# Moving the value product of an attention step ahead of the fourth score

## The chip, the cores and the metric

The kernel runs on one core of one Trainium2 chip. The metric is device time in microseconds (us) of one execution; three runs of the kernel before gave a median of 1087.22 us (1086.87 to 1089.32).

## What is computed

Two layers work on 2048 tokens of 256 features. Layer 0 is a modulated layer norm, attention over all 2048 tokens with 16 heads of 16 features, and a mixture of 8 experts (two of them per token) beside a shared expert. Layer 1 is a linear attention and a projection with binarized weights. The change lies in the attention of layer 0:

```python
q, k, v = (h @ Wq + bq), (h @ Wk + bk), (h @ Wv + bv)      # 16 heads of 16
scores = einsum('bnhd,bmhd->bnmh', q, k) / sqrt(16)
att = softmax(scores, axis=2)                              # over all 2048 keys
x = x + ga * (einsum('bnmh,bmhd->bnhd', att, v) + h)
```

## The kernel before, in words

**Tiling.** Attention is cut into 16 units, numbered u = 0 to 15: 4 chunks of 512 queries by 4 groups of 4 heads. A unit has 16 steps, t = 0 to 15, one for each tile of 128 keys. In a step TensorE computes, for each of the 4 heads, the scores of 128 keys against 512 queries into one PSUM bank (`score`, L658). ScalarE turns each into its exponential in SBUF (`prob`, L1142). TensorE then multiplies the four exponentials with the values, one column strip of the array for each head, and adds up over the 16 steps in PSUM bank 7 (`weigh`, L686). Here S0 to S3 are the four scores of a step, E0 to E3 their exponentials, and W the value product. The W issued in step t is that of step t-1; the W of a unit's last step is issued in step 0 of the next unit.

**Maxima.** The exponentials need the maximum of each query over all keys, and that is found a unit ahead. In each step TensorE also computes two pairs of 512-column score matmuls (`maxima`, L634; here M0 and M1), in banks 0 and 1 for M0 and 2 and 3 for M1, and VectorE reduces each pair (L1428). A step's maxima belong to a position 5 further on (`LEAD = 5`), so that the maxima of unit u+1 are complete in step 10 of unit u. VectorE then negates and transposes them (L1432, L1439), GpSimd splits them in two f16 halves (`split_max`, L1991 to L1994), and SyncE writes them with 16 small DMAs as two more rows of the query operand (`store_max`, L383). TensorE waits for these (`nm_in`) before the first score of the next unit. Unit 14 computes maxima in its steps 0 to 10 only, unit 15 none.

**The array's rows.** S0 and S2 use rows 0 to 49 of the array, S1 and S3 rows 64 to 113; each M pair has one matmul in either half. W uses all 128 rows.

**What sets the order.** Everything is a written-out queue for each engine, with semaphores between them. TensorE's queue in a step is S0, M0, S1, S2, M1, S3, W. With three score banks (4, 5, 6), each score waits for the exponential of the score three before it (`p_s`): S0 for E1 of the step before, S1 for E2, S2 for E3, and S3 for E0 of its own step. In a unit's first step S0 waits for E3 of the unit before instead, and S1 and S2 wait for nothing more. M0 and M1 wait for the reduction of the same banks one step before. W waits for E3 of the step that it weighs, and in step 1 also until VectorE has transposed the finished output of the unit before out of bank 7 (`o_s`, L1448), since it begins a new sum there. On ScalarE, E0 waits for S0 and for the W of two steps before (`pv_s`, L1141); E1 to E3 wait for their score alone. ScalarE and VectorE run units 1 to 13 as a hardware loop, with thresholds from registers, and units 0, 14 and 15 written out; TensorE's queue is written out throughout. Unit 15 has a fourth score bank, and transposes and router products for layer 0's experts stand behind W in some of its steps (`beside`).

**Around it.** GpSimd also adds residuals during units 0 and 1 and prepares the experts' down weights during unit 14; SyncE loads those (`load_down`) once the maxima of unit 14 have landed.

The order of a step, as it is written:

```python
score(0)
next_maxima(0)
score(1)
score(2)
next_maxima(1)
score(3)
weigh_before()
if beside:
    beside(t)
```

Of the kernel before, what the change touches and what calls it, by code (L numbers as in the profile page):

```python
# [23 lines left out]
G = 4  # L24
NG = H // G
NU = NC * NG
MT = T // P
# [42 lines left out]
def build(nc, x_in, wq, bq, wk, bk, wv, bv, routerT, gate_w, up_w, down_w, sg_w, sg_b, su_w, su_b,  # L70
# [18 lines left out]
    with ctx:  # L89
# [160 lines left out]
        def sem(name):  # L250
            names[name] = ctx.enter_context(nc.semaphore(name))
            return names[name]
# [19 lines left out]
        sc_ps, p_s, pv_s, o_s = sem("sc_ps"), sem("p_s"), sem("pv_s"), sem("o_s")  # L272
# [259 lines left out]
        def _(pe):  # L532
# [94 lines left out]
            def maxima(g, i, p, n):  # L627

                if not isinstance(n, int) or n >= 2:
                    pe.wait_ge(mx_read, n - 1)  # L630
                a, j, m = i // (2 * TPC), i // 2 % TPC, 2 * (i % 2) + p
                for b in range(2):
                    rows = slice(HALF * b, HALF * b + KR)
                    last = nc.tensor.matmul(ps[:, 2 * p + b, :], qst[rows, g, a, P * j:P * (j + 1)],  # L634
                                            kst[rows, GP * g + a, CH * m:CH * (m + 1)], start=True, stop=True)
                last.then_inc(mx_ps, 1)

            def unit(u, g, ahead, first=False, beside=None, banks=(4, 5, 6)):

                pe.wait_ge(nm_in, (u + 1) * (16 * MAX_LOADS))  # L640
                for t in range(MT):
                    run = (t + LEAD < MI and ahead >= 1) or (t + LEAD >= MI and ahead >= 2)
                    nxt = t + LEAD < MI
                    i = (t + LEAD) % MI
                    v, vg = (u + 1, (g + 1) % NG) if nxt else (u + 2, (g + 2) % NG)
                    if run and i == 0:
                        pe.wait_ge(q_in, (u + 3) * (16 * LOADS))
                    pairs = v * (2 * MI) + 2 * i

                    def score(k):  # L650
                        n = G * t + k
                        bank = banks[n % len(banks)]
                        if n >= len(banks):
                            pe.wait_ge(p_s, u * (G * MT) + n - len(banks) + 1)
                        elif n == 0 and not first:
                            pe.wait_ge(p_s, u * (G * MT))
                        rows = slice(HALF * (k % 2), HALF * (k % 2) + KR + NM)
                        nc.tensor.matmul(ps[:, bank, :], kst[rows, GP * g + k // 2, P * t:P * (t + 1)],  # L658
                                         qst[rows, g, k // 2, :], start=True, stop=True).then_inc(sc_ps, 1)

                    def next_maxima(p):
                        if run:
                            maxima(vg, i, p, pairs + p)

                    def weigh_before():
                        if t == 0 and not first:
                            weigh((g - 1) % NG, MT - 1)
                        if t >= 1:
                            pe.wait_ge(p_s, u * (G * MT) + G * t)
                            if t == 1 and not first:  # L670
                                pe.wait_ge(o_s, u)
                            weigh(g, t - 1)

                    score(0)
                    next_maxima(0)
                    score(1)
                    score(2)
                    next_maxima(1)
                    score(3)
                    weigh_before()  # L680
                    if beside:
                        beside(t)

            def weigh(g, t):
                for k in range(G):
                    last = nc.tensor.matmul(ps[VW * k:VW * (k + 1), 7, :], vp[:, g, t, k, :], prob[:, t % 2, k, :],  # L686
                                            start=t == 0, stop=t == MT - 1)
                last.then_inc(pv_s, 1)
# [25 lines left out]
            pe.wait_ge(q32_s, len(ITEMS) - EASY)  # L714
            pe.wait_ge(kst_in[2], 32 * LOADS)
            unit(0, 0, 2, first=True)

            for u in range(1, NU - 3):
                unit(u, u % NG, 2)
# [15 lines left out]
            def logits(c, bank, col):  # L735
# [13 lines left out]
                last.then_inc(lg_ps, 1)  # L749

            unit(NU - 3, 1, 2)

            def beside_last_but_one(t):
# [1507 lines left out]
```

## Time and profile before

| | |
|---|---|
| median of three runs | 1087.22 us (1086.87 to 1089.32) |
| time of the profiled execution | 1088.5 us |
| its span, first to last instruction | 1086.6 us |
| mean granted TensorE clock | 0.94 of full speed |
| busy: TensorE, VectorE, ScalarE, GpSimd | 938.6, 857.4, 649.5, 296.8 us |
| the 16 attention units | about 108.6 to 797.6 us of the span |

A timeline row is: start in us, length in us, engine and line, operation, tensors and shapes, how many instructions it covers, and in brackets the idle time before it with what ended it. PE is TensorE, PEld its weight loads, DVE VectorE, ACT ScalarE, POOL GpSimd, and SPq SyncE's DMA issues. In a merged row the length runs from the first start to the last end. Ends of matmuls are modelled, so distances between starts are the safer reading.

### The profile page before, as it was taken

The numbers are of one execution on the slowest core, as the hardware profiler recorded it, in microseconds if no ns is written. First come the engines' busy times: TensorE is split into PE (matmuls) and PEld (weight loads), VectorE is DVE, ScalarE is ACT, GpSimd is POOL, SyncE is SP. The second block draws the span as 40 slices with busy tenths as digits, with TensorE's granted clock in tenths as the row PEclk, the third lists the DMA queues.
The fourth block names the chain that finished last, engine by engine and source line by source line (L and its number), as shares of the span: only waits on it lengthen the run. The fifth ranks groups of instructions, "written<-read, shape, count | busy, mean of one in ns | idle before, by whom it ended". The sixth has DMA issues, their size and how long they took to land.

```text
span 1086.6 us, 18006 instructions
## 1 busy us (share of the span) xinstructions
PE 938.6 (86%) x5696; PEld 392.0 (36%) x5696; DVE 857.4 (79%) x1204; ACT 649.5 (60%) x1300; POOL 296.8 (27%) x351
## 2 busy tenths in 40 slices
PE   4987989999899999989899998995969989797766
PEld 3442212222222222222222222222337778696545
DVE  6599989889999989999899998973537755646665
ACT  0222868778778778778787787784634334353112
POOL 2052993001001311000000100084336620314463
PEclk9999889999999999999999999997888989898888
DMA  6480000024110110101101001210001253243221
GB/s 175 116 131 30 18 9 6 13 63 118 31 28 6 31 27 8 30 15 21 29 5 33 28 5 32 56 14 1 5 6 59 78 165 101 91 132 102 64 68 58
DMA packets 90461, 54.55 MB, mean 50 GB/s; under 512 B 49334, under 2 KB 86038, under 8 KB 90390
## 3 DMA queue, kind: packets, MB, share of 16 engines
q1 hardware_dynamic: 82806, 43.52, 15.9%
q0 software_dynamic: 3072, 8.39, 2.5%
q10 hardware_dynamic: 4512, 1.67, 0.7%
q8 instruction: 47, 0.77, 0.3%
q14 instruction: 24, 0.20, 0.1%
HBM read 28.63 MB, written 22.54 MB: 47 GB/s over the span
## 4 chain that ended last, share of the span: by engine, by line
PE 43%; SPq 13%; DVE 12%; issue 11%; POOL 8%; ACT 7%; DMA 4%; ACTq 1%; DVEq 0%; POOLq 0%
PE ps L686 12%; SPq L383 12%; PE ps L658 10%; ACT prob L1142 6%; PE ps L881 4%; DVE mxp L1428 3%; PE ps L634 3%; PE ps L907 2%; DMA qst<-nmp 2%; PE ps L569 2%; PE ps L783 1%; PE ps L966 1%; DMA yg<-y_slots,slots 1%; PE ps L580 1%; DVE x L1741 1%
## 5 line engine op out<-in xcount | busy, mean ns | idle before, releaser
L1428 DVE TENSOR_REDUCE mxp<-ps 128x2 f32<-128x1024 f32 x512 | 599.3, 1217 | 48.1 <-PE ps L634 32.7
L1142 ACT ACTIVATE prob<-ps 128x512 f32<-128x512 f32 x1024 | 528.2, 604 | 157.8 <-PE ps L658 157.8
L658 PE MATMUL ps<-qst,kst 50*128 50x512 f16 x1024 | 310.5, 395 | 58.0 <-DMA qst<-nmp 34.2
L686 PE MATMUL ps<-prob,vp 128*32 128x512 f32 x2048 | 282.1, 624 | 0.0
L634 PE MATMUL ps<-kst,qst 48*128 48x512 f16 x1024 | 264.6, 394 | 12.3 <-DVE mxp L1428 11.5
L658 PEld LDWEIGHTS ps<-qst,kst 50*128 50x128 f16 x1024 | 77.1, 95 | 387.1 <-ACT prob L1142 295.7
L634 PEld LDWEIGHTS ps<-kst,qst 48*128 48x128 f16 x1024 | 54.2, 94 | 99.8 <-DVE mxp L1428 86.8
L2029 POOL TENSOR_TENSOR att_u<-o_x,rec 128x256 f32<-128x256 f32 x16 | 9.9, 619 | 239.6 <-DVE rec L1452 239.3
L1991 POOL TENSOR_SCALAR nms<-nmT 128x32 f32<-128x32 f32 x16 | 4.8, 300 | 221.7 <-DVE nmT L1439 204.6
L686 PEld LDWEIGHTS ps<-prob,vp 128*32 128x32 f32 x2048 | 40.8, 109 | 64.4 <-issue 59.0
L1685 DVE TENSOR_TENSOR hdt<-ps,sgt 128x176 f32<-128x176 f32 x46 | 15.6, 338 | 48.3 <-ACT sgt L1206 45.9
L2189 POOL DMA_INDIRECT yg<-y_slots,slots x32 | 32.1, 1002 | 52.0 <-DMA y_slots<-ysb 30.5
L1206 ACT ACTIVATE sgt<-ps 128x176 f32<-128x176 f32 x46 | 14.6, 317 | 49.4 <-PE ps L881 49.4
L881 PE MATMUL ps<-gu_hi,th 128*128 x92 | 36.0, 392 | 1.8 <-issue 1.1
L895 PE MATMUL ps<-ident,hdt 128*88 128x128 f32 x92 | 18.9, 289 | 18.0 <-DVE hl L1689 18.0
L1314 DVE TENSOR_SCALAR xh<-x,mv,rs 128x256 f32<-128x256 f32 x56 | 21.0, 437 | 16.9 <-POOL rs L1944 13.6
L907 PE MATMUL ps<-d_hi,hh 88*128 x92 | 31.4, 341 | 2.4 <-issue 2.4
L2159 POOL DMA_INDIRECT x_slots<-h_tmA,slots x24 | 26.8, 1116 | 18.4 <-DVE slots L1571 11.5
L881 PE MATMUL ps<-gu_lo,th 128*128 x92 | 31.3, 340 | 0.0
L881 PE MATMUL ps<-gu_hi,tl 128*128 x92 | 31.0, 337 | 0.0
L1212 ACT ACTIVATE hh<-ps 88x256 fp32r<-88x256 f32 x46 | 17.5, 381 | 19.7 <-PE ps L895 19.4
L1219 ACT ACTIVATE ysb<-ps 128x256 f32<-128x256 f32 x46 | 17.6, 384 | 18.6 <-PE ps L907 18.6
(271 smaller groups left out, 1155.7 us busy)
## 6 DMA issues: line engine op xcount, KB each, us to landing
xg<-x_slots SPq DMA_DIRECT2D x46, 128.0 KB, 2.1
y_slots<-ysb SPq DMA_DIRECT2D x46, 128.0 KB, 1.7
x_slots<-zero SPq DMA_DIRECT2D x10, 512.0 KB, 3.0
qst<-nmp SPq DMA_DIRECT2D x248, 0.5 KB
att_t<-att_u SPq DMA_DIRECT2D x248, 8.0 KB, 1.8
qst<-q_parts SPq DMA_DIRECT2D x96, 32.0 KB, 1.9
kst<-k_parts SPq DMA_DIRECT2D x24, 128.0 KB, 6.0
x<-x SPq DMA_DIRECT2D x4, 512.0 KB, 9.2
```

The costliest lines, as they stand in the source:

```text
L383: sp.dma_start(rows[:, :, QD * q:QD * (q + 1)], nmp[at_:at_ + MI // 2, m, :]).then_inc(nm_in, 16)
L569: last = nc.tensor.matmul(ps[:, 4 + n % 2, :], w[:, k, P * ft:P * (ft + 1)], hT[:, k, CH * c:CH * (c + 1)], start=k == 0, stop=k == KT - 1)
L634: last = nc.tensor.matmul(ps[:, 2 * p + b, :], qst[rows, g, a, P * j:P * (j + 1)], kst[rows, GP * g + a, CH * m:CH * (m + 1)], start=True, ...
L658: nc.tensor.matmul(ps[:, bank, :], kst[rows, GP * g + k // 2, P * t:P * (t + 1)], qst[rows, g, k // 2, :], start=True, stop=True).then_inc ...
L686: last = nc.tensor.matmul(ps[VW * k:VW * (k + 1), 7, :], vp[:, g, t, k, :], prob[:, t % 2, k, :], start=t == 0, stop=t == MT - 1)
L881: last = nc.tensor.matmul(ps[:, 2 + i % 2, 0:2 * I], a[:, i % 2, k, :], b[:].rearrange("p e k n i -> p (e k n i)")[:, bass.ds(e * GW + k * ...
L907: last = nc.tensor.matmul(ps[:, 6, 0:D], a[:, i % 2, n, :], b[:].rearrange("p e n d -> p (e n d)")[:, bass.ds(e * (2 * D) + n * D, D)], st ...
L1142: nc.scalar.activation(prob[:, t % 2, k, :], ps[:, banks[(G * t + k) % len(banks)], :], ACT.Exp, scale=exp_scale).then_inc(p_s, 1)
L1314: nc.vector.tensor_scalar(dst, x_cols(t), mean, rs, ALU.subtract, ALU.mult).then_inc(xh_s, 1)
L1428: nc.vector.tensor_reduce(own, ps[:, 2 * p:2 * p + 2, :], AX.X, ALU.max).then_inc(mx_read, 1)
L2159: nc.gpsimd.indirect_dma_start(x_slots[part], bass.IndirectOffsetOnAxis(ap=slots[:, PARTS[part][0] + t, k:k + 1], axis=0), h_tm[part][:, t ...
L2189: nc.gpsimd.indirect_dma_start(yg[:, m % 4, :], None, y_slots[part], bass.IndirectOffsetOnAxis(ap=slots[:, TPC * d + j, k:k + 1], axis=0)) ...
```

## The change

`weigh_before()` moves from behind the fourth score to between the second maxima and the fourth score. A wait is added for step 0 of a unit: the value product of the unit before now states its own wait for that unit's last exponential.

```diff
                     def weigh_before():
                         if t == 0 and not first:
+                            pe.wait_ge(p_s, u * (G * MT))
                             weigh((g - 1) % NG, MT - 1)
                         if t >= 1:
                             pe.wait_ge(p_s, u * (G * MT) + G * t)
...
                     score(1)
                     score(2)
                     next_maxima(1)
+                    weigh_before()
                     score(3)
-                    weigh_before()
                     if beside:
                         beside(t)
```

## Rows read from the trace of the kernel before

**Rows 1.** The page's first part: engine, busy us, share of the span, instructions.

```profile
PE 938.6 (86%) x5696; PEld 392.0 (36%) x5696; DVE 857.4 (79%) x1204; ACT 649.5 (60%) x1300; POOL 296.8 (27%) x351
```

**Rows 2.** Who waited for whom, 160 to 700 us: total us, times, longest.

```profile
PEld ps L658 <- ACT prob L1142: 246.1, 382, 1.7
ACT prob L1142 <- PE ps L658: 112.5, 208, 2.3
PEld ps L658 <- DMA qst<-nmp: 31.7, 13, 2.7
```

**Rows 3.** The chain of waits, 409 to 418 us: start, length, what.

```profile
411.29 0.99 PE ps L686 x8
412.28 0.33 PE ps L658
...
412.64 0.04 ACTq L1141
...
413.38 0.39 PE ps L658
```

**Rows 4.** Timeline, 410 to 418 us, TensorE (M1, S3, W, S0) and ScalarE.

```profile
410.42 0.39 PE L634 MATMUL ps<-kst,qst 48*128 48x512 f16 x2
410.90 0.39 PE L658 MATMUL ps<-qst,kst 50*128 50x512 f16 x1
411.22 1.06 PE L686 MATMUL ps<-prob,vp 128*32 128x512 f32 x8
412.22 0.39 PE L658 MATMUL ps<-qst,kst 50*128 50x512 f16 x1
...
410.25 2.06 ACT L1142 ACTIVATE prob<-ps 128x512 f32<-128x512 f32 x4 [0.41 <-PE ps L658]
412.72 2.06 ACT L1142 ACTIVATE prob<-ps 128x512 f32<-128x512 f32 x4 [0.41 <-PE ps L658]
```

**Rows 5.** Timeline in unit 14: S0, and ScalarE in two steps.

```profile
711.55 0.39 PE L658 MATMUL ps<-qst,kst 50*128 50x512 f16 x1
...
711.97 2.06 ACT L1142 ACTIVATE prob<-ps 128x512 f32<-128x512 f32 x4 [0.33 <-PE ps L658]
714.36 2.06 ACT L1142 ACTIVATE prob<-ps 128x512 f32<-128x512 f32 x4 [0.33 <-PE ps L658]
```

**Rows 6.** Timeline around a unit's start: W of step 10; S0, M1, W of step 0; VectorE.

```profile
265.38 1.06 PE L686 MATMUL ps<-prob,vp 128*32 128x512 f32 x8
...
280.27 0.39 PE L658 MATMUL ps<-qst,kst 50*128 50x512 f16 x1 [1.46 <-DMA qst<-nmp]
...
280.73 0.59 PE L634 MATMUL ps<-kst,qst 48*128 48x512 f16 x2
...
281.75 1.06 PE L686 MATMUL ps<-prob,vp 128*32 128x512 f32 x8
...
280.92 2.36 DVE L1428 TENSOR_REDUCE mxp<-ps 128x2 f32<-128x1024 f32 x2 [1.65 <-PE ps L634]
283.19 0.70 DVE L1448 STREAM_TRANSPOSE o_x<-ps 128x512 f32<-128x512 f32 x1
```

**Rows 7.** Timeline: W in step 0 of unit 1 and of unit 14.

```profile
155.22 1.93 PE L686 MATMUL ps<-prob,vp 128*32 128x512 f32 x8
...
698.23 1.07 PE L686 MATMUL ps<-prob,vp 128*32 128x512 f32 x8
```

**Rows 8.** Timeline before unit 1: GpSimd's split of the maxima, and S0.

```profile
140.52 0.30 POOL L1991 TENSOR_SCALAR nms<-nmT 128x32 f32<-128x32 f32 x1
...
153.29 0.60 PE L658 MATMUL ps<-qst,kst 50*128 50x512 f16 x1 [3.98 <-DMA qst<-nmp]
```

**Rows 9.** Timeline: S0 of unit 14, GpSimd's down weights, the scores opening unit 15.

```profile
696.84 0.39 PE L658 MATMUL ps<-qst,kst 50*128 50x512 f16 x1 [1.49 <-DMA qst<-nmp]
...
709.55 8.88 POOL L2071 TENSOR_TENSOR d_raw<-d_raw,rows 88x4096 f32<-88x4096 f32 x1 [23.84 <-DMA d_raw<-down_w]
...
746.65 1.03 PE L658 MATMUL ps<-qst,kst 50*128 50x512 f16 x4 [10.24 <-DMA qst<-nmp]
```

**Rows 10.** Window of unit 14 without maxima: length; TensorE's, PEld's, VectorE's, ScalarE's, GpSimd's busy us; clock.

```profile
724.00:734.40 10.40, 8.04 (x50) 1.84 (x49) 2.93 (x13) 9.10 (x18) 10.23 (x5) 1.00 0.11 10
```

## The prediction

> **What bounds the kernel now.** I read the busy times first, then the waits over the attention, then the chain of waits through a few steps, then the timeline of one step, and last the timeline around a unit's start. The busy times [rows 1] show TensorE at 86% and VectorE at 79%, which decides nothing. The waits [rows 2] show two engines that wait for each other: scores wait for exponentials 382 times, and exponentials for scores 208 times, which is about once per step in that window. Only two arcs of such a loop can be on the path, and the chain of waits names them [rows 3]: E0, then S3, then W, then S0 of the next step, then E0 again. VectorE's reductions are not in it: a pair takes 2.36 us [rows 6] of a step of 2.47.
>
> The starts give the loop its parts [rows 4]. E0 starts at 410.25 and S3 at 410.90: 0.65. S3 to W: 0.32. W to S0: 1.00. S0 to E0 at 412.72: 0.50. The sum is 2.47, and the distance of the two ScalarE rows is 2.47. So no other wait fits in. ScalarE idles 0.41 us in each step, behind W. In unit 14 the same loop takes 2.39, because S0 to E0 is 0.42 there [rows 5]. The 0.08 of difference is the piece of ScalarE's sequencer at L1141 and what surrounds it [rows 3], which the hardware loop needs for E0's second threshold.
>
> At a unit's start there is another limit. S0 waits for the DMAs of the maxima: 1.46 us in [rows 6], 13 times in the window [rows 2]. From W in step 10 to S0 of the next unit is 280.27 - 265.38 = 14.89 us. That stretch starts where VectorE finishes the maxima in step 10 and then doesn't depend on how long TensorE's steps are.
>
> **The change part by part.** Nothing is added but one wait, and that is already met: S0 of the same step waits for the same exponential. No DMA moves. The count of matmuls is the same.
>
> *Removed from the loop.* W no longer stands between S3 and S0. The old loop becomes E0, W's end or S3, S0, E0 and has over 1 us to spare.
>
> *The new loop.* S3 now stands behind W, W behind M1, and M1 behind S2, which waits for E3 of the step before. S3 feeds E3. So E3, S2, M1, W, S3, E3 is a closed loop of its own. Its parts:
> - E3 to S2, as E0 to S3: 0.65 [rows 4].
> - S2 to M1: the part of M1 in S2's row half has to follow it. At a unit's start four matmuls follow each other in that half (S0, M0, S2, M1). The last ends at 280.73 + 0.59 = 281.32, the first at 280.27 + 0.39 = 280.66, so one takes 0.66 / 3 = 0.22 [rows 6].
> - M1 to W, as S3 to W: 0.32. W to S3, as W to S0: 1.00 [rows 4].
> - S3 to E3: not shown directly, since before the change only E0 is late. From below 0.38, if E3, which has one wait where E0 has two, gains by it. From above 0.50, if it costs what E0 costs in the hardware loop. I take 0.42 [rows 5]: the extra of L1141 belongs to the second threshold, and E3 has none.
>
> The sum is 0.65 + 0.22 + 0.32 + 1.00 + 0.42 = 2.61, against 2.47. The order that fills TensorE's wait for E0 puts one more pass, M1, in series with W. VectorE needs 2.36, so it doesn't bind; ScalarE idles 0.6 us before E3 in place of 0.4 before E0. Every 0.01 in the step is 0.14 per unit and 1.9 us in all.
>
> *A unit's start.* After W in step 15 come S3 (1.00), E3 (0.42), then S0, which in this step waits for E3 (0.65), then three passes of 0.22 and 0.32 to W: 3.05. Measured from W in step 10, S0 would be there after 5 x 2.61 + 1.00 + 0.42 + 0.65 = 15.1 us, and the maxima land after at most 14.9. So the pause for the DMAs is gone, and late next is E3. The next W (step 1) waits until the old output is transposed. Its reductions start 0.65 after S0, the transpose 2.27 after them and takes 0.70 [rows 6]; with 0.05 for the signal W comes 3.67 after S0, so 3.67 - 0.98 = 2.69 after the W before it. S3 of step 1 now stands behind that wait; what that costs is in the 2.69.
>
> *A unit* is then 3.05 + 2.69 + 14 x 2.61 = 42.28 us. Before, 13 units took 698.23 - 155.22 = 543.01, or 41.77 each [rows 7]. That is +0.51 each and +6.6 for 13. The loss is small because the longer steps eat the pause, and with it the half-rate stretches that followed some pauses: W takes 1.93 in place of 1.06 in the first of [rows 7].
>
> *Unit 0.* Its steps become longer too, about 3 us in all. But the maxima for unit 1 come out of GpSimd's queue, which reaches them at 140.52 with no idle time before it [rows 8], and S0 waits 3.98 us for them. So S0 stays at 153.29. Its W follows after 0.98 at full clock, where it took 155.22 - 153.29 = 1.93: -0.95. If the cover were gone it would be +3.
>
> *Units 14 and 15.* W of step 0 in unit 14 is at +6.6 - 0.95 = +5.7. Its S0 is at +6.1, since S0 to W shrinks from 698.23 - 696.84 = 1.39 to 0.98 [rows 7, 9]. The maxima land some 0.25 earlier than S0, and SyncE's load of the down weights, which waits for them and not for S0, moves by +5.8. From there GpSimd's queue sets the pace up to S0 of unit 15, which waits 10.24 us [rows 9]; this hides unit 14's longer steps. In unit 15 the start is at half rate, and S3, which no longer runs beside other scores, holds up the transposes behind it by one pass, 2 x 0.22 = 0.4. The rest of unit 15 waits for GpSimd.
>
> The sum is 5.8 + 0.4 = +6.2 us. The profiled execution has a time of 1088.5 us, 1.9 over its span, so it would be at 1094.7. The median of the runs is 1.3 lower, and I forecast from the median: 1093 us.
>
> **A rule that speaks against it.** TensorE rests about 0.5 us per step between S1 and S2 in the new loop. In unit 14's steps without maxima it rests 0.47 us or so of 2.39, and the granted clock stays at 1.00, which is 2.4 GHz [rows 10]. The Trainium skill, "TensorE: Matmul & The Clock Gate", section "A second HAM failure mode: psum-queue depth-cycling", tells of a kernel with 512-column matmuls cycling through PSUM banks, whose short rests made the clock swing between its two levels. By that page this kernel would lose more than the sum says; by the rows here it loses nothing. It is the third rival.
>
> **The rivals.**
> 1. *Faster: W hides fully and VectorE's reductions become the bound.* If W really filled a wait that TensorE has anyway, a step would shrink to VectorE's pair, 2.36. A unit would be held by the maxima: 2.69 + 9 x 2.36 + 14.9 + 0.98 = 39.8, which is 2.0 less than now, 13 x -2.0 = -26: 1061 us. It decides as soon as S2 to S3 through M1 and W is under 1.3 us. For it: ScalarE's idle 0.41 does stand behind W now [rows 4]. Against: 0.22 + 0.32 + 1.00 = 1.54.
> 2. *Slower: E3 pays the hardware loop's extra.* S3 to E3 is 0.50, a step 2.69, a unit 3.13 + 2.69 + 14 x 2.69 = 43.5. That is 13 x 1.7 = 22, less 1 and plus the 0.4: about 1109 us. For it: E0 does pay it in 13 units. Against: the piece on the chain carries E0's second wait's line [rows 3].
> 3. *The clock swings.* If one step in ten ran at 1.2 GHz, W alone would add 0.87 [rows 7] to each of 21 steps, with its neighbours some 30 us: above 1110.
> 4. *The pause stays*, since the maxima too come later than I think by 1 us: +13, 1106 us.
> 5. *No change*: S3 to E3 is 0.39. The step is 2.58, and 3 x -1.9 takes back the 6.2.
>
> **How the numbers follow.** The forecast's mechanism with a step of 2.56 to 2.65 has a chance of 0.65, rival 1 of 0.08, rival 2 of 0.12, rival 3 of 0.05, rival 4 of 0.05; 0.05 stays for a change that shows nowhere. This kernel's measurement tells 0.2%, 2.2 us, from no change. Within the mechanism 0.12 falls within 0.2% (rival 5), 0.04 below and 0.49 above. So faster 0.12, same 0.17, slower 0.71. The mechanism's own range is 1086 to 1101; up to rival 2 the range is 1086 to 1109. It leaves out rivals 1 and 3 and part of the edges, under 0.2.
>
> **What would show it.** Right: the distance of the W rows inside a unit is 2.61 in place of 2.47; ScalarE's idle time stands before E3, so its rows split into threes and ones; the chain shows L658, L634, L686, L658, L1142; waits of L658 for the DMAs nearly vanish except before units 1 and 15; 13 units take some 550 us. Wrong: a step near 2.4 (rival 1) or 2.69 (rival 2), W rows of 1.9 inside units (rival 3), or DMA waits of a microsecond at units' starts (rival 4).

## The result and the profile after

The changed kernel takes 1104.54 us (median of four runs, 1099.20 to 1108.05), beside 1088.27 us (1086.87 to 1096.91) of the kernel before. The ratio is 1.014, 95% interval 1.0098 to 1.0181: slower, by 11 to 20 us. The forecast was 1093 with a range of 1086 to 1109 and a chance of 0.71 for slower. The side and the range hold; the forecast's own term, +6, is less than half of the measured difference. The changed kernel's runs lie 9 us apart, so the profiled execution (1101.15 us, span 1099.1) is one of the shorter ones; its span is 12.5 us longer than that of the kernel before.

The steps come first. This is the changed kernel's timeline of TensorE in two steps (L658 scores, L634 maxima, L687 value product), and ScalarE's rows beside it.

```profile
395.69 1.07 PE L687 MATMUL ps<-prob,vp 128*32 128x512 f32 x8
396.69 0.39 PE L658 MATMUL ps<-qst,kst 50*128 50x512 f16 x2
396.91 0.38 PE L634 MATMUL ps<-kst,qst 48*128 48x512 f16 x2
397.13 0.38 PE L658 MATMUL ps<-qst,kst 50*128 50x512 f16 x1
397.76 0.39 PE L658 MATMUL ps<-qst,kst 50*128 50x512 f16 x1 [0.25 <-ACT prob L1143]
397.77 0.60 PE L634 MATMUL ps<-kst,qst 48*128 48x512 f16 x2
398.30 1.06 PE L687 MATMUL ps<-prob,vp 128*32 128x512 f32 x8
...
397.11 2.06 ACT L1143 ACTIVATE prob<-ps 128x512 f32<-128x512 f32 x4 [0.54 <-PE ps L658]
399.72 2.06 ACT L1143 ACTIVATE prob<-ps 128x512 f32<-128x512 f32 x4 [0.54 <-PE ps L658]
```

The row at 396.69 is S3 together with S0 of the next step. E3 starts at 397.11, 0.42 after it. S2 starts at 397.76, 0.65 after E3, and is the row that waited. W follows at 398.30 (0.54, M1 between them), and S3 comes 1.00 after W. So 0.42 + 0.65 + 0.54 + 1.00 = 2.61 us, which is the distance of the two W rows and of the two ScalarE rows. In [rows 4] the wait was S3's, for E0, and the distance 2.47. ScalarE's idle time (0.54 us) now stands before E3: each row of four begins with E3 and runs on through E0, E1 and E2. The prediction's sign, rows of three and one, shows only at a unit's start.

The chain of waits through two steps names the same loop (start, length, what):

```profile
399.73 0.59 ACT prob L1143
400.32 0.05 issue
400.37 0.39 PE ps L658
400.76 0.22 PE ps L634 x2
400.97 1.00 PE ps L687 x8
401.97 0.37 PE ps L658 x2
402.34 0.59 ACT prob L1143
```

The maxima, which [rows 3] doesn't have, are now a link of 0.22, and the piece of ScalarE's sequencer at L1141 is gone from the chain.

The start of a unit, timeline of the changed kernel, TensorE, ScalarE and VectorE:

```profile
406.12 1.07 PE L687 MATMUL ps<-prob,vp 128*32 128x512 f32 x8
407.12 0.39 PE L658 MATMUL ps<-qst,kst 50*128 50x512 f16 x1
408.28 0.37 PE L658 MATMUL ps<-qst,kst 50*128 50x512 f16 x1 [0.78 <-ACT prob L1143]
...
409.24 1.06 PE L687 MATMUL ps<-prob,vp 128*32 128x512 f32 x8
...
412.05 1.07 PE L687 MATMUL ps<-prob,vp 128*32 128x512 f32 x8
...
407.54 0.60 ACT L1143 ACTIVATE prob<-ps 128x512 f32<-128x512 f32 x1 [0.55 <-PE ps L658]
...
411.19 0.70 DVE L1449 STREAM_TRANSPOSE o_x<-ps 128x512 f32<-128x512 f32 x1
```

The wait of S0 at 408.28 was ended by E3 (407.54 to 408.14), not by a DMA as in [rows 6]. The last of the maxima's DMAs landed at 407.82 by the trace, 0.3 us before E3 ended, so the margin is small. The list of waits still names these DMAs for the weight load of S0 (12.5 us in 12 waits, 160 to 700 us); lead7_new below shows that they don't hold it. W to W is 3.12 us there, and 2.81 into the next step.

Windows, columns as in [rows 10]. First the kernel before, in units 1 to 13; then the changed kernel, in units 1 to 13 and around unit 15.

```profile
160.00:700.00 540.00, 498.06 (x3319) 116.77 (x3315) 498.44 (x467) 427.74 (x829) 58.70 (x109) 0.98 0.12 28
```

```profile
160.00:700.00 540.00, 480.70 (x3262) 100.36 (x3261) 489.87 (x460) 422.02 (x816) 58.82 (x109) 1.00 0.12 27
755.00:815.00 60.00, 55.60 (x301) 20.04 (x302) 25.02 (x78) 33.93 (x66) 26.25 (x20) 0.77 0.03 3
```

With the pause gone, TensorE's clock stays at 2.4 GHz (1.00) through the units, where it was 0.98. TensorE is busy less, 480.7 for 498.1 us, and the kernel is slower. In unit 15 the mean granted clock is 0.77; in the kernel before it was 0.84 (746.6 to 797.6 us).

The milestones of the two profiled executions, from W and S0 rows. Those of before are in [rows 7] and [rows 9], but for the last W, which comes first here; the others are the changed kernel's.

```profile
796.49 1.06 PE L686 MATMUL ps<-prob,vp 128*32 128x512 f32 x8
```

```profile
154.62 1.06 PE L687 MATMUL ps<-prob,vp 128*32 128x512 f32 x8
...
706.31 1.06 PE L687 MATMUL ps<-prob,vp 128*32 128x512 f32 x8
...
755.11 1.03 PE L658 MATMUL ps<-qst,kst 50*128 50x512 f16 x3 [8.60 <-DMA qst<-nmp]
...
810.26 1.07 PE L687 MATMUL ps<-prob,vp 128*32 128x512 f32 x8
```

| | before | after | difference so far |
|---|---|---|---|
| W in step 0 of unit 1 | 155.22 | 154.62 | -0.6 |
| W in step 0 of unit 14 | 698.23 | 706.31 | +8.1 |
| S0 of unit 15 | 746.65 | 755.11 | +8.5 |
| the last W | 796.49 | 810.26 | +13.8 |
| end of the span | 1086.6 | 1099.1 | +12.5 |

### The profile page after: what moved, and what is told of

Read it like the earlier page. It is cut to its first block, busy times and chain, and to the rows that moved or that the text cites. A ratio compares the mean times of both kernels' runs of the same rounds, so it can differ in the third digit from the quotient of the medians.

```text
span 1099.1 us, 18006 instructions
## 1 busy us (share of the span) xinstructions
PE 932.9 (85%) x5696; PEld 374.0 (34%) x5696; DVE 854.4 (78%) x1204; ACT 651.8 (59%) x1300; POOL 296.4 (27%) x351
## 4 chain that ended last, share of the span: by engine, by line
PE 61%; ACT 13%; DVE 10%; POOL 5%; issue 4%; DMA 3%; SPq 3%; ACTq 1%; DVEq 0%; POOLq 0%
PE ps L687 21%; PE ps L658 16%; ACT prob L1143 12%; PE ps L634 5%; PE ps L882 3%; SPq L383 3%; PE ps L908 2%; PE ps L569 2%; PE ps L580 1%; PE ps L967 1%; PE ps L784 1%; DMA yg<-y_slots,slots 1%; DMA d_raw<-down_w 1%; PE ps L725 1%; PE ps L544 1%
## 5 line engine op out<-in xcount | busy, mean ns | idle before, releaser
L658 PE MATMUL ps<-qst,kst 50*128 50x512 f16 x1024 | 297.0, 394 | 77.3 <-ACT prob L1143 66.5
L687 PE MATMUL ps<-prob,vp 128*32 128x512 f32 x2048 | 280.4, 620 | 3.8 <-ACT prob L1143 2.0
L634 PE MATMUL ps<-kst,qst 48*128 48x512 f16 x1024 | 248.5, 386 | 9.6 <-DVE mxp L1429 9.6
L658 PEld LDWEIGHTS ps<-qst,kst 50*128 50x128 f16 x1024 | 72.4, 94 | 445.4 <-ACT prob L1143 387.2
L687 PEld LDWEIGHTS ps<-prob,vp 128*32 128x32 f32 x2048 | 41.2, 109 | 114.9 <-ACT prob L1143 102.8
L634 PEld LDWEIGHTS ps<-kst,qst 48*128 48x128 f16 x1024 | 52.8, 95 | 30.7 <-DVE mxp L1429 20.5
```

## The experiments

Where a kernel starts from the changed one its edit is shown against that; otherwise against the kernel before. Ratios are to runs of the kernel before on the same chip.

### m1_last: the second maxima behind the fourth score

```diff
                     score(2)
-                    next_maxima(1)
                     weigh_before()
                     score(3)
+                    next_maxima(1)
```

> Queue order S0, M0, S1, S2, W, S3, M1: the second maxima go behind the fourth score, W stays ahead of it. Theory (the new loop is E3, S2, M1, W, S3, E3, and M1 is in it only because it is queued between S2 and W): the step falls from 2.61 to 0.65 + 0.32 + 1.00 + 0.42 = 2.39 us. The maxima of step 10 then finish about 1.4 us later against W, so the pause for the DMAs at a unit's start comes back and a unit is about 42.2 us, nearly as long as with the change (42.44). Total 1 to 5 us below the changed kernel, so about 8 to 12 us above the kernel before. Rival (W ahead of S3 costs this by itself, through ScalarE starting again for E3): the step stays 2.6 us and the total goes above the changed kernel.

Measured: 1115.91 us, ratio 1.0245 (1.0194 to 1.0296). The profile's W rows in a unit, and ScalarE:

```profile
335.78 1.07 PE L687 MATMUL ps<-prob,vp 128*32 128x512 f32 x8
...
338.17 1.07 PE L687 MATMUL ps<-prob,vp 128*32 128x512 f32 x8
...
334.81 2.07 ACT L1143 ACTIVATE prob<-ps 128x512 f32<-128x512 f32 x4 [0.32 <-PE ps L658]
```

The step is 2.39 us, as the loop without M1 gives. So M1 is what made it 2.61, and W ahead of S3 costs the step nothing by itself. The total went the other way than expected, 11 us above the changed kernel in place of 1 to 5 below it. The late maxima bring back the pause at each unit's start, and I had priced what follows it at full clock. Between the W of step 0 in unit 1 and that in unit 14, 13 units took 43.68 us each in place of 42.2. The three that open with a W row of 1.06 or 1.07 us took 42.14 to 42.25; the other ten, with W rows of 1.24 to 1.93, took 43.08 to 46.14. The mechanism of the step holds, the time doesn't.

### m1_early: the second maxima ahead of the third score

```diff
                     score(1)
+                    next_maxima(1)
                     score(2)
-                    next_maxima(1)
                     weigh_before()
                     score(3)
```

> Queue order S0, M0, S1, M1, S2, W, S3: the second maxima go ahead of S2, so they don't follow S2's wait for E3. Theory: the step is 2.39 us as above, and the maxima are early, so a unit is about 40.6 us, against 41.77 before and 42.44 with the change. 13 units save 15 us against the kernel before; unit 15 still loses 4 to 5. Total about 1077 us, 10 below the kernel before. Rival (VectorE becomes the bound once M1 and S2 wait in one queue): the step is 2.45 or more, M1 waits for the reductions in each step, and the total stays within 0.5% of the kernel before.

Measured: 1087.89 us, ratio 0.998 (0.9937 to 1.0023). The W rows of its profile:

```profile
334.39 1.06 PE L687 MATMUL ps<-prob,vp 128*32 128x512 f32 x8
...
336.78 1.06 PE L687 MATMUL ps<-prob,vp 128*32 128x512 f32 x8
```

The step is 2.39 again, which confirms the loop a second time from the other side and rules out VectorE as its bound. But the time equals that of before, 11 us above the expectation. Against the changed kernel it is some 17 us less. The expected gain went into units' starts, where the DMAs are waited for again (a unit is 41.25 us on average in place of 40.6), and into unit 15. In the profile, an execution of 1091.6 us and the longest of the four, the W of unit 15's step 0 is 6.7 us earlier than before the change, and the last W 5.4 us later.

### pv_first: the order of two waits on ScalarE, old order on TensorE

```diff
-                        act.wait_ge(sc_ps, u * (G * MT) + G * t + k + 1)
                         if k == 0 and not (first and t < 2):
                             act.wait_ge(pv_s, u * MT + t - 1)
+                        act.wait_ge(sc_ps, u * (G * MT) + G * t + k + 1)
```

> The kernel before, with one edit on ScalarE: E0's wait for the value product of two steps before stands ahead of its wait for S0, not behind it. Theory (the 0.08 us between looped and written-out units is that second wait's threshold, computed after S0 has come): S0 to E0 falls from 0.50 to 0.42 in units 1 to 13, their step from 2.47 to 2.39, 9 steps of a unit count before the maxima's DMAs hold it, 9 x 0.08 x 13 = 9 us less: about 1078. Rival (the 0.08 us is the cost of any looped wait): the step stays 2.47 and the time does not move.

Measured: 1083.07 us (1081.23 to 1096.97), ratio 0.9963 (0.9897 to 1.003), not told apart from no change. The profiled execution is the longest of the four, 1096.97. In its profile:

```profile
334.48 1.06 PE L686 MATMUL ps<-prob,vp 128*32 128x512 f32 x8
...
336.87 1.06 PE L686 MATMUL ps<-prob,vp 128*32 128x512 f32 x8
...
335.90 2.06 ACT L1142 ACTIVATE prob<-ps 128x512 f32<-128x512 f32 x4 [0.33 <-PE ps L658]
```

The looped unit's step is 2.39 where it was 2.47, and ScalarE idles 0.33 for 0.41. So the 0.08 us is the second wait's work behind S0, as [rows 3] suggested, and E3, with one wait, is free of it. Little of it reached the total: the pause at a unit's start grows as the steps shrink. TensorE's scores wait 25.4 us for the maxima's DMAs in 160 to 700 us, where it was 19.9, and a unit takes 41.75 us on average, where it was 41.77.

### pv_first_new: the same edit in the changed kernel

> The changed kernel with E0's wait for the value product first. Theory: E0 is not in the new order's loop, so the step stays 2.61 us and the total within 2 us of the changed kernel (1100 to 1108), where the same edit took 0.08 us off the old order's step. Rival (ScalarE's threshold work delays each restart, E3's too): the step falls to 2.53 and the total by 15 us.

Measured: 1104.41 us, ratio 1.013 (1.0059 to 1.0202), as expected. W to W is 2.61 in its profile as in the changed kernel's. The same edit that shortens one order's step leaves the other's alone: E0 is in the old loop and not in the new one.

### lead7_old: the maxima two steps further ahead, old order

```diff
-LEAD = 5
+LEAD = 7
```

> The kernel before with the maxima two steps further ahead (LEAD = 7 in place of 5), nothing else. Theory (before the change a unit's length was held by the maxima's DMAs, and that pause is what hid most of the new order's loss): the pause at a unit's start vanishes, S0 of a unit follows E3 of the unit before, a unit is 2.7 + 2.4 + 2.6 + 13 x 2.474 = 39.9 us in place of 41.8, 13 units save 24 us: about 1064. TensorE's clock stays at its higher level through units 1 to 13. Rival (the pause is not the maxima's but comes from something else at a unit's start): the time stays within 0.5% of the kernel before.

Measured: 1064.40 us (1064.09 to 1065.92), ratio 0.9783 (0.9736 to 0.9829). The expected 1064 is met. The timeline of TensorE at a unit's start, and the W of the unit before's step 0:

```profile
321.32 1.07 PE L686 MATMUL ps<-prob,vp 128*32 128x512 f32 x8
...
359.70 0.37 PE L658 MATMUL ps<-qst,kst 50*128 50x512 f16 x1 [0.17 <-ACT prob L1142]
...
361.17 1.06 PE L686 MATMUL ps<-prob,vp 128*32 128x512 f32 x8
```

S0 waits for E3 and for no DMA, and a unit is 361.17 - 321.32 = 39.85 us, against a mean of 41.77 before. The window of its units has the clock at 1.00:

```profile
160.00:660.00 500.00, 473.16 (x3191) 112.80 (x3193) 477.87 (x449) 411.55 (x799) 60.30 (x108) 1.00 0.12 29
```

### lead7_new: the same in the changed kernel

> The changed kernel with LEAD = 7. Theory: there is no pause left in it, so the earlier maxima bring nothing: the step stays 2.61 and a unit 42.4 us or at most 0.1 less, the total within 3 us of the changed kernel (1098 to 1108). Beside the old order with LEAD = 7 it is then 35 to 40 us slower, more than twice the 16 us of the original pair. Rival (the new order too waits for the maxima): it gains as the old order does.

Measured: 1099.38 us (1097.92 to 1100.91), ratio 1.0104 (1.0055 to 1.0154). A unit's W rows are 42.44 us apart, as without the edit, and no score waits for the maxima's DMAs in 160 to 700 us. So the pause was the kernel before's alone, and with it removed from both the value product's new place costs 35 us (1099.38 - 1064.40) in place of 16. Of these, 13 x (42.44 - 39.85) = 34 us are in units 1 to 13. The first runs' difference was small because the old order had 13 x (41.77 - 39.85) = 25 us of pause to lose.

```profile
369.71 1.07 PE L687 MATMUL ps<-prob,vp 128*32 128x512 f32 x8
...
412.15 1.07 PE L687 MATMUL ps<-prob,vp 128*32 128x512 f32 x8
```

### old_u15: the changed kernel with the old order in unit 15

```diff
-                    weigh_before()
-                    score(3)
+                    if u < NU - 1:
+                        weigh_before()
+                        score(3)
+                    else:
+                        score(3)
+                        weigh_before()
```

> The changed kernel with the old order in unit 15 alone. The changed kernel's profile shows +8.5 us up to S0 of unit 15 and +5.3 us inside unit 15. Theory (in unit 15 the four banks let S3 start without the value product; with the new order S3 waits behind it, steps go from 1.96 to 2.07 us and at half rate S3 and the transposes behind it come up to 1.3 us later each time, which pushes the chain through GpSimd): unit 15 takes again about 50 us and the total falls 4 to 5 us below the changed kernel, about 1096. Rival (unit 15 is long because it starts later against the clock's swings, whatever its order): no gain, and times above 1105 us still occur.

Measured: 1097.85 us (1096.83 to 1102.65), ratio 1.008 (1.0038 to 1.0122). That is 6.7 us below the changed kernel by medians, on another chip's runs; the intervals of the two ratios overlap a little. S0 of unit 15 and the last W in its profile:

```profile
755.87 1.03 PE L658 MATMUL ps<-qst,kst 50*128 50x512 f16 x4 [8.38 <-DMA qst<-nmp]
...
804.28 1.07 PE L691 MATMUL ps<-prob,vp 128*32 128x512 f32 x8
```

Unit 15 starts as late as in the changed kernel (755.11) and takes 48.41 us, not 55.15. So the rival, that the late start makes it long whatever the order, falls.

### only_u15: the kernel before with the new order in unit 15

The condition above with its branches exchanged, so that only unit 15 has the new order.

> The kernel before with the new order in unit 15 alone. Theory: up to unit 15 nothing moves, and unit 15 costs by itself the 5 to 7 us that separate the changed kernel from the one with the old order there: 1093 to 1096. Rival (the loss in unit 15 needs its later start): within 2 us of the kernel before.

Measured, ten runs: 1091.56 us (1087.73 to 1103.65), ratio 1.0027 (0.999 to 1.0064). The 1093 to 1096 expected are not met: a loss of 3 us is likeliest, and none is not excluded. S0 of unit 15 and the last W in its profile, which are 51.49 us apart:

```profile
746.98 1.03 PE L658 MATMUL ps<-qst,kst 50*128 50x512 f16 x3 [10.25 <-DMA qst<-nmp]
...
798.47 1.06 PE L691 MATMUL ps<-prob,vp 128*32 128x512 f32 x8
```

### m1_early_old_u15

The edit of m1_early in units 0 to 14, the old order in unit 15.

> S0, M0, S1, M1, S2, W, S3 in units 0 to 14 and the old order in unit 15. Theory: the gain of the short step in units 0 to 14 (the profile of m1_early has W of step 0 of unit 15 at 740.9 us against 747.6 before) is no longer lost in unit 15: about 1080, 7 to 8 below the kernel before and as much below m1_early. Rival: unit 15 was not what lost it, and the time stays at 1088.

Measured, ten runs: 1084.79 us, ratio 0.9968 (0.9945 to 0.9991). It is faster than the kernel before by 0.1 to 0.6%, where 7 to 8 us were expected. Three pairs now put unit 15's part at 3.1 us (here against m1_early), 3.2 (only_u15) and 6.7 us (old_u15).

### lead7_pv: the version that beats both

LEAD = 7 and the two waits of pv_first exchanged; TensorE's order as before the change.

> The kernel before with LEAD = 7 and E0's wait for the value product ahead of its wait for S0. Theory: with the pause gone the 0.08 us per step that pv_first took off the loop is no longer given back at the units' starts. A unit is 39.9 - 13 x 0.083 = 38.8 us, 13 units save a further 14 us against lead7_old: 1050. Rival (VectorE's 2.36 us and its share of transposes become the bound at 2.39): the gain is under 5 us.

Measured: 1053.52 us (1050.10 to 1058.03), ratio 0.9662 (0.9601 to 0.9723). It is 3.4% faster than the kernel before and 11 us below lead7_old, where 14 were expected. Its unit is 38.93 us: with no pause at units' starts to give it back, the 0.08 us of a step counts.

### lead7_m1_early: the changed order at its best

LEAD = 7, the waits exchanged, S0, M0, S1, M1, S2, W, S3 in units 0 to 14.

> Queue order S0, M0, S1, M1, S2, W, S3 in units 0 to 14, the old order in unit 15, LEAD = 7, and E0's wait for the value product first. Theory: its loop is 2.39 us as the old order's is now, and its unit's start 3.1 + 2.8 is longer than the old order's 2.7 + 2.4, so a unit is about 39.6 us, 0.8 above lead7_pv: 1058 to 1062. Placing W ahead of S3 has no advantage of its own even with M1 out of the way. Rival (hiding W under the wait for E0 is worth something once nothing else binds): it is below lead7_pv.

Measured: 1064.59 us (1061.88 to 1067.62), ratio 0.9754 (0.9701 to 0.9808), 11 us above lead7_pv and a little above the 1058 to 1062 expected. Its unit:

```profile
323.11 1.06 PE L691 MATMUL ps<-prob,vp 128*32 128x512 f32 x8
...
362.96 1.07 PE L691 MATMUL ps<-prob,vp 128*32 128x512 f32 x8
```

That is 39.85 us, 0.92 more than lead7_pv's. Its steps are 2.39 as lead7_pv's, its unit's start longer (3.12 and 2.81 between W rows, where lead7_pv has 2.62 and 2.39). So W under the wait for E0 has no worth of its own here, and at a unit's start it costs. Each order has one wait of ScalarE for TensorE per step, with W in it.

## Why the prediction was right, and where it was too small

**The loop** was right in each part: E3 to S2 0.65, S2 to W 0.54, W to S3 1.00, S3 to E3 0.42, sum 2.61 as forecast. m1_last and m1_early take M1 out of it and give 2.39. Rival 2 (E3 at 0.50) falls by the 0.42 in the trace and by pv_first_new, and rival 5 (0.39) by the same 0.42. Rival 1 (VectorE's 2.36 as the bound) doesn't occur. Rival 3, the clock's swing inside units, doesn't either: no W of the changed profile is over 1.07 us between units 1 and 14. The Trainium skill's section on short rests in PSUM cycling ("TensorE: Matmul & The Clock Gate", "A second HAM failure mode: psum-queue depth-cycling") doesn't describe this kernel, since its rests in each step leave the clock at 2.4 GHz. The trace has 0.25 us of rest before S2, where the prediction said about 0.5.

**The pause that hides the loss** was right. From W in step 10 to the next S0 the trace has 15.2 us for the 15.1 forecast. And lead7_old and lead7_new show the pause directly: taking it away is worth 24 us to the old order, while the new order's unit keeps its length. Rival 4 (the pause stays) falls.

**A unit's start was mis-sized.** The prediction had 3.05 and 2.69 between W rows, the trace has 3.12 and 2.81. S0 there comes 0.74 after E3 (407.54 to 408.28) where I took 0.65. It isn't the DMAs that add this 0.09, since lead7_new, whose maxima land some 5 us before E3 ends, has the same 0.74; what adds it stays open. And W comes 0.16 after the transpose's end (411.19 + 0.70 to 412.05) where I took 0.05. Together 0.19, less the rounding of the steps, makes a unit 42.44 in place of 42.28 and 13 units +8.7 in place of +6.6. Unit 1's start gained 0.60 for the 0.95 forecast, as E3 of unit 0 came later than the maxima.

**Unit 15 was mis-sized most.** The step of the prediction that failed is that S3 "holds up the transposes behind it by one pass, 2 x 0.22 = 0.4" and that "The rest of unit 15 waits for GpSimd". From S0 to the last W the changed profile has 55.15 us and the one of before 49.84: +5.3. Its start shows one part of it. TensorE's timeline, the changed kernel:

```profile
756.07 1.93 PE L687 MATMUL ps<-prob,vp 128*32 128x512 f32 x8
757.93 0.60 PE L658 MATMUL ps<-qst,kst 50*128 50x512 f16 x1
...
760.47 1.93 PE L687 MATMUL ps<-prob,vp 128*32 128x512 f32 x8
...
763.63 1.71 PE L687 MATMUL ps<-prob,vp 128*32 128x512 f32 x8 [0.26 <-ACT prob L1143]
```

The kernel before:

```profile
747.62 1.93 PE L686 MATMUL ps<-prob,vp 128*32 128x512 f32 x8
...
751.50 1.40 PE L686 MATMUL ps<-prob,vp 128*32 128x512 f32 x8
...
753.61 1.06 PE L686 MATMUL ps<-prob,vp 128*32 128x512 f32 x8
```

W to W is 4.40 and 3.16 in the changed kernel, and 3.88 and 2.11 before. At half rate W takes 1.9 us, and with the new order all of it stands in E3's loop, while four banks had let all scores go ahead of it. Where the clock is up, W to W is 2.07 for 1.96. The transposes of chunk 1 are at 780.00 us, 12.8 after the 767.22 of before, of which 8.5 are the later start.

That is only a part of it. GpSimd's cover did hide most of this first stretch: the W of step 11 is at 791.39 for 782.28 before, +9.1, only 0.6 more than at S0. The other 4.7 us come behind it, where the changed kernel takes 18.87 us to the last W and the kernel before 14.21. There only_u15, with the new order, takes 15.38, and old_u15, with the old order, 15.35. In that stretch TensorE's clock was low for a part in the changed kernel (the last W rows but one and two take 1.94 and 1.35 us) and in old_u15 (1.25 and 1.52); in only_u15 and the kernel before they take 1.07. With these rows at the higher clock the order costs 1.2 us there (15.38 for 14.21); the rest of the 4.7 came together with the low clock. Some 1.3 us of the profile's difference is won again behind the last W.

**What the other profiles say of unit 15.** From S0 to the last W, the seven profiles with the old order there have 47.35 to 51.00 us, and the six with the new order 51.49 to 61.87, whatever the time at which the unit starts. The order does lengthen unit 15.

**What stays open.** The terms add up to the profiled pair's 12.5 us, not to the 16 between the medians. By how much the order lengthens unit 15 was not settled: three pairs of medians say 3.1 to 6.7 us, and how much of it falls to the clock's low stretches, which occur with either order, no run separates. Runs of one and the same kernel lie up to 16 us apart, and the changed kernel's runs lie in two pairs near 1100 and 1108, of which only one was profiled. A part of that spread is not attention's: behind the last W ten profiles have 287.7 to 290.8 us, and three, of both orders, 295.4 to 296.0.

## What to carry to other kernels

When a piece of work is moved under a wait, write down the closed loop it leaves and the one it enters, with what stands between in the engine's queue: here the new loop had the same four parts and one pass more. Then ask what a longer or shorter step does to the pause at the next boundary; 25 us of pause hid most of this loss, and the same pause, with the low clock behind some of them, ate much of the gain of three edits that did shorten the step (m1_last, m1_early, pv_first). A limit at the boundary is to be removed first (one constant here, 2.2%), and only then the step is worth working on.

## What was not expected of the hardware

A wait whose threshold a looped engine computes cost 0.08 us when it stood behind the late one, and nothing when it stood ahead of it (0.41 and 0.33 us of idle time per step on ScalarE). TensorE's rest of 0.25 us before S2 in each 2.61 us step left the clock at 1.00 for more than 500 us, while pauses of 1.5 us at units' starts before the change were followed by W rows of 1.32 to 1.94 us at six of the starts of units 2 to 14 and of 1.06 or 1.07 at the other seven.
